# A four-stage transformer block on one core: first-stage buffers shared with later stages, and loads, splits and copies at three stage seams reordered

### Which function is being tuned?

```
def reference(x, ...):                      # x: 32 x 750 x 320, fp32
    h = tok(x, w1, w2, ln_pre, ln_post)     # 3008 tokens of 2560 values
    h = h + attn(layernorm(h), wq_a, q_ln, wq_b, wkv_a, kv_ln, wkv_b, wo)
    h = h + ffn(layernorm(h), base_W, base_b, router, A, B, expert_map)
    return h
def tok(x):
    x = rms_norm(stack 8 frames of x) * ln_pre           # ... x 2560
    h = x @ w1.T                                         # 1024 wide
    h = silu(h[512:]) * h[:512]
    return rms_norm(h @ w2.T) * ln_post                  # 1024 wide
def attn(x):   # 32 heads, latent queries (256) and keys (64 + 64 rotated)
    q = rms_norm(x @ wq_a.T) @ wq_b.T ; kv = rms_norm(x @ wkv_a.T)[:64] @ wkv_b.T
    return softmax(causal(q k^T * scale)) v @ wo.T
def ffn(x):    # a linear layer plus routed low-rank updates
    return x @ base_W.T + base_b + lora(x, router, A, B) * 2
```

### What does the change do?

Five things are changed together.

- `tok_up` now lives in buffers that later stages own: its weights' split slots in the output weights' tiles, its raw pieces in `OutRaw`, its raw weights in the shared ring, its sums of squares in `k_t`. The weight slots go from 12 to 11, and the steps at which weights are prepared move.
- W2 is loaded after the loads of step 200 of 210 and `wa` after those of step 205, by SyncE, inside `tok_up`.
- The last five steps of the last group run bank by bank (15 matmuls a bank) instead of step by step, and VectorE takes each bank on its own signal. VectorE no longer waits for the identity at its start.
- In `tok_down` the first W2 piece is split before the first g piece.
- In `attention` the pair weights are split first; the value and key copies come after the first latent copy; four memsets go to GpSimd; the output weights' eight early pieces are spread, one in each body of 16 steps; the first eight loads of `attn_out` are issued in the last full body.

```diff
 # tok_up
-    NS, NT, NR, NWR = KH + 2, 5, 6, 6
+    NS, NT, NR, NWR = KH + 1, 5, 6, 6
-        FILL = [(2, 1), (2, 2), (2, 6), (2, 7), (2, 8), (3, 1), (3, 2), (3, 3), (3, 6), (3, 7)]
+        FILL = [(2, 1), (2, 6), (2, 7), (2, 8), (2, 9), (3, 1), (3, 2), (3, 3), (3, 6), (3, 7)]
...
                 if s in STORE:
                     store(STORE[s])
+                if s == STEPS - KH:
+                    sp.wait_ge(s_lo_done, NI * KH)
+                    sp.wait_ge(rate_made, len(TOKC))
+                    for n in range(4):
+                        ws.load(sp, n)
+                if s == STEPS - 5:
+                    sp.wait_ge(rate_done, len(TOKC))
+                    sp.dma_start(k_t[:].rearrange("p (n w) -> p n w", n=KM), d["wa"]).then_inc(wa_in, 16)
...
             dve.wait_ge(fac_in, 16)
-            dve.wait_ge(ident_in, 16)
...
-                dve.wait_ge(used, KH * g + KH)
+                if g == NI * PAIR - 1:
+                    dve.wait_ge(last_made, m + 1)
+                else:
+                    dve.wait_ge(used, KH * g + KH)
...
+                if s == STEPS - NT:
+                    break
...
+            for m in range(MB):
+                for s in range(STEPS - NT, STEPS):
+                    i, pr, kk = place(s)
+                    w, q = width(pr), KH * i + kk
+                    if m == 0:
+                        pe.wait_ge(lo_done, s + 1)
+                    th, tl = t_hi[s % NT][:, 0:w], t_lo[s % NT][:, 0:w]
+                    o = ps[(NI * PAIR - 1) % 2][m][:, 0:w]
+                    sh, sl = (x[q % NS][:, P * m:P * m + P] for x in (s_hi, s_lo))
+                    nc.tensor.matmul(o, sh, tl, start=False, stop=False)
+                    nc.tensor.matmul(o, sl, th, start=False, stop=False)
+                    last = nc.tensor.matmul(o, sh, th, start=False, stop=(kk == KH - 1))
+                last.then_inc(last_made, 1)
 # tok_down
-                        for n in range(NW):
-                            ws.load(sp, n)
...
-            act.dma_start(wa, d["wa"]).then_inc(wa_in, 16)
...
+                    if first(t, 1):
+                        ws.split_hi(act, 0)
                     act.wait_ge(g_in[u % 2], 16 * nth(kb, u))
...
 # attention
-            for q in range(4):
-                ow.load(sp, q)
-                if early(k, m, 6) is not None and early(k, m, 6) < 4:
-                    ow.load(sp, 4 + early(k, m, 6))
+                if early(k, m, 2) is not None:
+                    ow.early_load(sp, early(k, m, 2))
+                if isinstance(k, int) and k == N // U - 1 and 4 <= m < 4 + ox.SLOTS:
+                    for b in range(2):
+                        sp.wait_ge(o_stored[b], 16 * N // 4)
+                    ox.load(sp, m - 4)
             run_steps(sp, N, DEPTH, U, body, last=1)
-            for s in range(ox.SLOTS):
-                for b in range(2):
-                    sp.wait_ge(o_stored[b], 16 * N // 4)
-                ox.load(sp, s)
...
-            for i in range(4):
-                act.wait_ge(v_made, i + 1)
-                ...
+            def values_and_keys():
+                ...
+                nc.scalar.activation(k_tb[64:P, :], k_t[0:64, 0:TOK], ACT.Copy).then_inc(keys_done, 1)
             act.wait_ge(w_in[0], 16)
...
+                    if first(j, 1):
+                        values_and_keys()
...
-            for i in range(NPT):
-                nc.vector.memset(prob_t[i][64:P], 0.0).then_inc(zeroed, 1)
-            nc.vector.memset(zero[:], 0.0).then_inc(zeroed, 1)
-            nc.vector.tensor_copy(k_tb[0:64, :], k_t[64:P, 0:TOK]).then_inc(keys_done, 1)
-            dve.wait_ge(table_in, 48)
             split(0, 0, 0)
             split(0, 0, 1)
+            dve.wait_ge(table_in, 48)
...
-                if early(k, m, 6) is not None:
-                    ow.split_lo(dve, early(k, m, 6))
+                if early(k, m, 12) is not None:
+                    ow.early_lo(dve, early(k, m, 12))
...
-            pool.wait_ge(zeroed, NPT + 2)
+            for i in range(NPT):
+                nc.gpsimd.memset(prob_t[i][64:P], 0.0).then_inc(cleared, 1)
```

More of the change, by code:

```diff
@@ L16 @@
+import itertools
 import math
@@ L303, in before, with tok_up @@
         return self.at[k - self.n] if k >= self.n else None
-def tok_up(nc, d, ident):
+def tok_up(nc, d, ident, ring, k_t, ow, ox, ws, wa_in):
     KH = KIN // 2
@@ L316, in tok_up @@
         c_t = mem.sb("c_t", [P, 2 * MB, TOK])
-        s_hi = [mem.sb(f"s_hi{i}", [P, HID], F32R) for i in range(NS)]
-        s_lo = [mem.sb(f"s_lo{i}", [P, HID], F32R) for i in range(NS)]
+        assert HID == 512
+        s_hi = ow.hi + [mem.sb(f"s_hi{i}", [P, HID], F32R)[:] for i in range(len(ow.hi), NS)]
+        s_lo = ow.lo + [mem.sb(f"s_lo{i}", [P, HID], F32R)[:] for i in range(len(ow.lo), NS)]
         t_hi = [mem.sb(f"t_hi{i}", [P, W], F32R) for i in range(NT)]
         t_lo = [mem.sb(f"t_lo{i}", [P, W], F32R) for i in range(NT)]
[L321 to L325, removed]
+        raw = [ox.all[:, i, 0:W] for i in range(NR)]
+        both = [ox.all[:, NR + i, 0:W] for i in range(2)]
+        w_raw = ow.raw[0:NWR]
+        ssq = k_t[:, 0:TOK]
+        sq = [x[:, 0:4 * SUB] for x in ow.raw[NWR:NWR + 2]]
         fac = mem.sb("fac", [P, KIN])
@@ L348, in tok_up @@
         used = mem.sem("used")
+        last_made = mem.sem("last_made")
         taken = mem.sem("taken")
@@ L443, in load_weights @@
                         sp.wait_ge(s_lo_done, old + 1)
-                    sp.dma_start(w_raw[w_slots.slot(k)][:],
+                    sp.dma_start(w_raw[w_slots.slot(k)],
                                  d["w1"][:, KH * kh + kk, HID * mh:HID * mh + HID]).then_inc(w_in[w_slots.slot(k)], 16)
@@ L491, in weights_sum @@
                 pool.wait_ge(scaled, 2 * nth_w_sum[q] + 2)
-                nc.gpsimd.tensor_tensor(a[:], a[:], b[:], SEVEN[q // KH].op_a).then_inc(sum_done, 1)
+                nc.gpsimd.tensor_tensor(a, a, b, SEVEN[q // KH].op_a).then_inc(sum_done, 1)
             nc.gpsimd.memset(ones[:], 1.0).then_inc(ones_set, 1)
@@ L534, in first_piece @@
                     at = KH * kh + kk
-                    nc.scalar.activation(dst[:], w_raw[w_slots.slot(k)][:], ACT.Copy,
+                    nc.scalar.activation(dst, w_raw[w_slots.slot(k)], ACT.Copy,
                                          scale=fac[:, at:at + 1]).then_inc(sem, 1)
@@ L546, in second_piece @@
                     free_slot(q)
-                    nc.scalar.activation(s_hi[q % NS][:], w_raw[w_slots.slot(w_of[q][0])][:], ACT.Copy).then_inc(s_hi_done, 1)
+                    nc.scalar.activation(s_hi[q % NS], w_raw[w_slots.slot(w_of[q][0])], ACT.Copy).then_inc(s_hi_done, 1)
             first_piece(0)
@@ L607, in weights_lo @@
                     at = KH * p.a[0][1] + kk
-                    ins = nc.vector.scalar_tensor_tensor(s_lo[q % NS][:], w_raw[w_slots.slot(k)][:], fac[:, at:at + 1],
-                                                         s_hi[q % NS][:], ALU.mult, ALU.subtract)
+                    ins = nc.vector.scalar_tensor_tensor(s_lo[q % NS], w_raw[w_slots.slot(k)], fac[:, at:at + 1],
+                                                         s_hi[q % NS], ALU.mult, ALU.subtract)
                 else:
-                    ins = nc.vector.tensor_tensor(s_lo[q % NS][:], w_raw[w_slots.slot(w_of[q][0])][:], s_hi[q % NS][:],
+                    ins = nc.vector.tensor_tensor(s_lo[q % NS], w_raw[w_slots.slot(w_of[q][0])], s_hi[q % NS],
                                                   ALU.subtract)
@@ L637, in diagonal @@
                     dve.wait_ge(rate_made, c - 1)
-                nc.vector.tensor_tensor(sq[c % 2][0:SUB, :].rearrange("p (j n) -> p j n", j=4),
+                nc.vector.tensor_tensor(sq[c % 2][0:SUB].rearrange("p (j n) -> p j n", j=4),
                                         ident[0:SUB, 0:SUB].unsqueeze(1).broadcast_to((SUB, 4, SUB)),
@@ L675, in _ @@
                     link.fill()
+                    dve.wait_ge(ident_in, 16)
                     for c in range(2):
@@ L724, in _ @@
                         pe.wait_ge(diag_done, c + 1)
-                        nc.tensor.matmul(ps[g % 2][2 + n][:, 0:4 * SUB], ones[0:SUB, :], sq[c % 2][0:SUB, :],
+                        nc.tensor.matmul(ps[g % 2][2 + n][:, 0:4 * SUB], ones[0:SUB, :], sq[c % 2][0:SUB],
                                          start=True, stop=True).then_inc(rate_made, 1)
@@ L743, in _, with tok_down @@
                 last.then_inc(used, 1)
+            for m in range(MB):
[11 more added lines that the diff above has]
+                last.then_inc(last_made, 1)
     return mem
-def tok_down(nc, d, split, ring, ident, qn_hi, qn_lo, k_t, ow, ox):
+def tok_down(nc, d, ring, ident, qn_hi, qn_lo, k_t, ow, ox, ws, wa_in):
     W = QR + KR + RO
@@ L795, in tok_down @@
         NW = 4
-        ws = split.pieces(ring, [d["w2"][:, n, :] for n in range(4)])
         ws.into([(w2_hi[:, n, :], w2_lo[:, n, :], None) for n in range(4)])
```

(79 more changed lines are left out.)

### What does the profiler show before the change?

How to read it: one execution, slowest core, us unless ns; L and a number is a source line. 1 busy time by engine, 2 the same in 40 slices (tenths; PEclk the granted TensorE clock), 3 DMA queues, 4 the chain that set the end, 5 groups by cost and what they waited for, 6 DMA issues and landing times. The chain is left out here.

```text
span 2514.2 us, 45922 instructions
## 1 busy us (share of the span) xinstructions
PE 2367.1 (94%) x14716; PEld 2056.5 (82%) x14716; DVE 1807.6 (72%) x3550; ACT 1247.0 (50%) x3736; POOL 1234.2 (49%) x1012
## 2 busy tenths in 40 slices
PE   8999999988699996899999999989999997999998
PEld 6888878866466676899999999878888875999998
DVE  8865586795456666888888898755776556777775
ACT  5664354441344555899999999823223222111110
POOL 5764686784022224876676767610676553111110
PEclk9999999999899998999999999989999998999999
DMA  7654587666656552211111111197788996211111
GB/s 249 206 178 124 183 260 239 217 217 211 222 168 212 185 177 80 74 43 49 42 49 45 45 46 41 47 309 229 212 254 244 293 274 223 71 68 68 67 67 50
DMA packets 318257, 379.44 MB, mean 151 GB/s; under 512 B 25472, under 2 KB 260480, under 8 KB 317952
## 3 DMA queue, kind: packets, MB, share of 16 engines
q1 hardware_dynamic: 310176, 348.10, 44.2%
q0 software_dynamic: 7184, 25.69, 2.6%
q10 hardware_dynamic: 720, 3.67, 0.4%
HBM read 295.59 MB, written 81.79 MB: 150 GB/s over the span
## 5 line engine op out<-in xcount | busy, mean ns | idle before, releaser
L1518 ACT ACTIVATE attn_prob<-attn_prob,attn_bias 94x94 f32<-94x94 f32 x1024 | 366.9, 361 | 44.4 <-DVE attn_bias L1597 43.1
L740 PE MATMUL up_ps<-up_t_lo,up_s_hi 128*128 128x502 f32 (+1 forms) x840 | 332.9, 396 | 24.4 <-DVE up_t_lo L655 24.4
L741 PE MATMUL up_ps<-up_t_hi,up_s_lo 128*128 128x502 f32 (+1 forms) x840 | 329.2, 392 | 0.0
L742 PE MATMUL up_ps<-up_t_hi,up_s_hi 128*128 128x502 f32 (+1 forms) x840 | 328.5, 391 | 0.0
L506 POOL TENSOR_TENSOR up_both<-up_raw 128x502 f32<-128x502 f32 (+1 forms) x150 | 240.9, 1610 | 114.0 <-DVE up_t_lo L655 83.3
L1638 POOL TENSOR_TENSOR attn_prob<-attn_prob,attn_share 94x752 f32<-94x752 f32 x128 | 187.1, 1462 | 173.7 <-DVE attn_share L1605 173.7
L1886 DVE TENSOR_TENSOR out_t_lo<-early_raw,out_t_hi 128x512 fp32r<-128x512 f32 x168 | 159.1, 951 | 151.1 <-ACT out_t_hi L1865 150.2
L1851 POOL TENSOR_TENSOR early_raw<-early_raw 128x512 f32<-128x512 f32 x120 | 172.1, 1439 | 194.7 <-DMA early_raw<-o_t 193.7
L1865 ACT ACTIVATE out_t_hi<-early_raw 128x512 fp32r<-128x512 f32 x168 | 105.0, 631 | 305.2 <-POOL early_raw L1851 148.8
L655 DVE TENSOR_TENSOR up_t_lo<-up_both,up_t_hi 128x502 fp32r<-128x502 f32 (+1 forms) x150 | 164.3, 1097 | 83.8 <-ACT up_t_hi L564 82.3
L2026 POOL TENSOR_TENSOR ffn_res<-shared_k_t,ffn_bias 128x1024 f32<-128x1024 f32 x24 | 58.7, 2448 | 316.1 <-DVE ffn_o L2148 295.8
(11 more groups left out here) (238 smaller groups left out, 6368.8 us busy)
## 6 DMA issues: line engine op xcount, KB each, us to landing
early_raw<-o_t SPq DMA_DIRECT2D x288, 256.0 KB, 5.0
up_raw<-x_f SPq DMA_DIRECT2D x240, 251.0 KB, 3.3
up_w_raw<-w SPq DMA_DIRECT2D x120, 256.0 KB, 4.0
up_raw<-x_f SPq DMA_DIRECT2D x120, 250.0 KB, 3.6
shared_ring<-wvo SPq DMA_DIRECT2D x96, 256.0 KB, 5.1
o_t<-attn_o_t SPq DMA_DIRECT2D x128, 188.0 KB, 1.9
shared_ring<-wo SPq DMA_DIRECT2D x32, 512.0 KB, 6.6
y<-early_raw POOLq DMA_DIRECT2D x24, 512.0 KB, 3.5
```

What stands on the lines that cost most here:

```text
L740: nc.tensor.matmul(o, sh, tl, start=(kk == 0), stop=False)
L741: nc.tensor.matmul(o, sl, th, start=False, stop=False)
L742: last = nc.tensor.matmul(o, sh, th, start=False, stop=(kk == KH - 1))
L1518: last = nc.scalar.activation(prob[u % NPR][0:SEQ, h, part], prob[u % NPR][0:SEQ, h, part], ACT.Exp, bias=bias[u % 2][0:SEQ, n:n + 1], sca ...
```

### How long did it take before?

| what | value |
|---|---|
| median of 3 runs | 2515.33 us (2512.67 to 2517.78) |
| the profiled execution, its own time | 2515.87 us |
| its span in the trace | 2514.2 us |
| mean granted TensorE clock | 0.976 |
| PE busy | 2367.1 us, 94% |
| DVE busy | 1807.6 us, 72% |
| ACT busy | 1247.0 us, 50% |
| POOL busy | 1234.2 us, 49% |
| bytes moved | 379.44 MB, 151 GB/s |

### What was predicted before the run?

The prediction took TensorE to bound every stage, so gains lie where it idles, at the seams. Terms 9 + 2 + 3 + 5 + 2 + 1 = 22 us, less 2 us risk, gave 2495 us, range 2484 to 2508.

### Faster or slower?

Change in run time: -0.2%.

The changed kernel took 2510.76 us (median of 13 runs, 2505.13 to 2514.72) against 2515.33 us before (also 13 runs, of which twelve lie between 2509.92 and 2518.66 and one at 3918.62). The ratio is 0.998, with a 95% interval of 0.9972 to 0.9988. So it is faster by 4.6 us, 0.2%, where 20 us (0.8%) were forecast. The profiled execution took 2511.18 us, its span 2509.5 us, its mean granted clock 0.974.

A forecast was written before the change was run, and what follows sets the result against it.

The forecast's parts named there:

- I take 4 us of new stall for this: End of tok_up: W2 and wa sharing the x queue, plus the earlier x deadline, cost 4 us, cancelling the banks' gain.
- The prediction's own way to the other side: Loads starve x over 10 us, TensorE's clock falls, 11 slots cost a few us in six products: 2528 us; slower: 0.04.
- The seam behind the first stage: Between tok_up and tok_down: banks save 3.9 us; g landing some 6 us sooner and the W2 split, 2.5 us, together 9.
- Less traffic for the second tile of the second stage: In tok_down, less traffic for the second tile gives perhaps 2 us more.
- Attention's first steps: Start of attention: the 5.6 us wait for weights shrinks, part given back to key copies: 3 us less.
- Spreading the early output-weight pieces: Attention's first body: spreading the early splits should return about 5 us.
- Each spread piece fits into slack: In attention's bodies, each spread early output-weight piece fits into slack; part of the 5 us term.
- Eleven weight slots and weight sums in a row on GpSimd: In tok_up, the risk from one weight slot fewer: 2 us taken off the gain.
- The start without VectorE's wait for the identity: Kernel start: without the identity wait, the 11.7 us start loses about 1 us.
- `attn_out`'s first matmul: The 9.1 us wait before attn_out loses the load's latency, keeps last store, barrier and splits: 2 us less.

### Why was the prediction wrong?

The forecast was 2495 us, 20 us faster, within 2484 to 2508. The measured time is 2510.76 us, 4.6 us faster than 2515.33 us. The direction was right and the size wasn't. The prediction gave a chance of 0.07 to a time within 0.2% of the one before, and that is where it came out.

**Main cause.** The first stage's last ten steps took 38.3 us where they had taken 27.2. Two parts of the change met there. W2 (2 MB) and the latent weights (1.5 MB) were queued ahead of the last x pieces, which then landed after 8.6 us instead of 4.1. And the last five steps ran bank by bank, which wants the fifth piece after 12 matmuls instead of 48. With the loads issued behind the last x piece, and nothing else altered, the kernel took 2501.64 us, 9.1 us less. Neither part does it alone: early loads with the last five steps in order made the ten steps 0.9 us longer (28.1 us, the whole 2507.81 us), the bank order with the loads back in the second stage 4.7 us (31.9 us, the whole 2510.23 us), both together 11.1 us. The step of the prediction that failed is "I take 4 us of new stall for this". It named the right mechanism and gave it about a third of its size, because it took the load of the queue and the earlier deadline side by side. What counts is that they meet: 5 split pieces last 13.6 us at 12 matmuls a piece (2.7 us each), and 3.4 us at three matmuls (0.7 us each). Of the 11.1 us, 8.0 are waits; most of the rest is TensorE's clock, whose granted share is 0.50 (1.2 GHz) from about 610.4 to 620.6 us. There matmuls follow each other in 0.42 us and not in 0.23. The prediction's own way to the other side, over 10 us of stall with a falling clock, is thus what happened in these ten steps; the kernel still ended faster than before, and not at 2528 us, because the seam behind them and other stretches gained.

The x pieces issued just ahead of W2 landed in 2.9 us and the six right behind it in 8.7 us; with the loads issued behind the last x piece those six landed in 3.9 us. The Trainium skill, "DMA: Bandwidth & Descriptors", section "Queues, rings and completion order", says that on each DMA engine the descriptors of a ring are consumed in ring order. By that rule a piece issued behind 2 MB waits for them, and these landing times agree. The order isn't all, though: in the kernel before, the first piece of g was issued just ahead of W2 and still took 10.1 us to reach ScalarE, against 7.0 us with W2 gone from behind it. The same page, section "Issuing engines are not separate DMA queues", says that DMAs of other issuing engines run on the same 16 engines and interleave; by it, issuing the loads from another engine would not have freed the DMA engines, and no run here tried that.

**The seam behind the first stage: 12.9 us forecast, 9.3 us measured.** The prediction gave 3.9 us to the banks, and 9 us to the W2 split (2.5) and the earlier landing of the first piece of g, the first stage's result (some 6), together. From the last matmul's end to the first load of the next stage it was 8.5 us before and 4.6 after, so 3.9. From g's arrival at ScalarE to the first matmul, 3.8 and 1.4, so 2.4. Only the landing was mis-sized: from issue to ScalarE's start 10.1 us before and 7.0 after, so 3.1 and not 6. What of the 7.0 us the stage's other loads cost, which are issued behind the piece, no run shows. The whole stretch from the start of the last ten steps to the first matmul of the second stage was forecast 9 us shorter; it came 1.7 us longer. That is 10.7 of the 15.8 us by which 2510.76 us missed 2495.

**Less traffic for the second tile of the second stage: 2 us forecast, none seen.** The stage took 318.2 us in both kernels. In the profiles of the six altered kernels it took 314.7 to 319.6 us, so a gain of 2 us would not stand clear of that spread.

**Attention's first steps: 3 us forecast, 2.5 measured.** From the first transpose to step 8 attention took 2.5 us less. The wait for the pair weights fell from 5.6 to 0.4 us, and a new one of 3.6 us for the key copies came, as foreseen.

**Spreading the early output-weight pieces: 5 us forecast, about nothing kept.** Steps 8 to 16 of attention's 128 did gain 6.0 us, so that term was right. "Each spread piece fits into slack" failed: steps 16 to 127 lost 6.2 us. With the pieces bunched again the early steps took 47.3 us and the later ones 561.6 us, as before the change (47.1 and 560.9), and the whole was 2509.79 us, no slower than 2510.76 us. Idle time was taken for slack: from 1072 to 1200 us of the kernel before ScalarE was busy for 118.8 of 128 us, VectorE for 112.1. But TensorE, VectorE and ScalarE hand each step on in turn, and TensorE's waits for ScalarE in the later steps are 9.3 us with the pieces spread and 5.7 us without. That is 3.6 us of the loss; where the rest goes stays open.

**The rest.** Eleven weight slots and weight sums in a row on GpSimd: 2 us forecast, 4.0 measured up to step 200; preparing the weights sooner removed the 2.2 us that lay in steps 150 to 160, 1.3 us of it net, and the cause of the other 2.7 us stays open. The start without VectorE's wait for the identity: 1 us forecast, 2.9 measured (1.9 to 3.0 us in the seven profiled kernels without that wait), because VectorE had stood for 9.4 us for that load. `attn_out`'s first matmul: 2 us forecast, 3.7 measured, though in the other five kernels that spread the pieces the profiles show 1.5 to 3.6 us. Another 2.0 us came inside `attn_out`, which no run isolates. These three came out 5.6 us better than forecast and hid that much of the miss; for the two in `attn_out` no cause is shown, so that part is luck.

### What carries over to other kernels?

- A prefetch for the next stage belongs behind the last load that the current stage waits for, not ahead of it. Moved back by nine and four steps in the issue order, the same 3.5 MB made the kernel 9.1 us faster.
- An order of work that finishes one accumulator after the other shortens the tail behind the last matmul, and in exchange wants all its inputs at once. Check how many pieces are buffered and how fast the new order eats them before counting the tail.
- Moving work out of a crowded ramp into a steady loop pays only if the loop has slack on its dependency chain. Read that from who waits for whom in the loop, not from an engine's busy share, and compare the loop's pace before and after.

### What did the runs show of the hardware?

- The DMA engines moved 405 GB/s from 606 to 612 us in the changed kernel, loads and stores together, and 429 GB/s from 610 to 616 us with the loads behind the last x piece, nearly all of it the loads of W2 and the latent weights. The Trainium skill, "DMA: Bandwidth & Descriptors", section "Where 436 GB/s comes from", puts the ceiling of the SBUF ports at 435 GB/s, and both windows stay below it and come close. The same section puts the share of HBM at about 358 GB/s a core and says that this binds for transfers between HBM and SBUF; both windows lie above it, with one core at work.
- In the changed kernel TensorE's granted clock fell to 0.50 at about 610.4 us, in its second wait (2.9 us): ahead of it lay a wait of 2.5 us and three matmuls, and ahead of those unbroken work. A single wait of 2.8 us, in the run with the loads back in the second stage, also lowered it: the window from 613.4 to 616.6 us shows 0.50. Waits of 2.1 and 0.2 us, in the run with the loads behind the last x piece, did not: the windows from 604 to 612 and 610 to 616 us show 1.00.
